# Expert tiles written straight to the output by indirect writes, with the residual and the second bias added on the way

## The chip, the cores and the metric

The kernel runs on one core of a Trainium2 chip. The metric is the device time of one execution in microseconds (us). The core has TensorE (PE; its weight loads are listed as PEld), VectorE (DVE), ScalarE (ACT), GpSimd (POOL) and SyncE (SP). SyncE only issues DMAs here. GpSimd issues the indirect DMAs, which scatter or gather 128 rows by 128 row numbers.

## The reference, cut to what matters

Two transformer layers run one after the other on x of shape (2, 1024, 256), that is 2048 tokens, with a context of 77 rows per batch. Each layer is a cross-attention with a residual and then a feed-forward part. The first layer's part is a block of its own: causal self-attention with 16 heads, and a mixture of 8 experts of which every token takes 2, at most 320 tokens an expert. The second layer's part is the one that the change touches most. Every token goes to exactly one of 8 experts, and its own value is added:

```python
x = x + _L1_ffn_ref(x, Wg, bg, W1, b1, W2, b2)
# in it, for the token's expert e = argmax(x @ Wg + bg), on the normalised x:
#   h = relu(x @ W1[e] + b1[e])      (256 -> 1024)
#   y = h @ W2[e] + b2[e]            (1024 -> 256)
```

The call is made on the layer norm of x, and the result is added to x itself (the residual). The output is x after that, (2, 1024, 256) in float32.

## The kernel before, in words

The 2048 tokens are 16 tiles of 128 rows (NT = 16), taken in 4 chunks of 4 tiles (NCH, CT). X holds the tokens with every residual that was added so far, H other rows of the same shape; both are in SBUF as 128 partitions x 16 x 256, as two tensors. The program is written engine by engine, and each engine runs its list in order; semaphores tie them together.

The stages in order: (1) entry and projections, chunk by chunk. For each chunk ScalarE casts a first (L747, `hi`) and a second (L751, `mid`) bfloat16 part of the queries and keys, GpSimd makes the third, and SyncE stores the three (L459, `send_parts`, 12 DMAs of 128 KB) to DRAM. (2) Head attention in NS = 8 groups; SyncE loads the parts back (L468) and, for each group, the rows of the maxima (L475, `load_max_rows`). GpSimd copies the values of a group (L633, `stage_v`) up to 3 groups ahead. (3) Output projection, routing and the first layer's experts; rows go to their experts through `xe_dram` and come back through `ye_dram` by indirect DMAs. (4) The second layer's cross-attention. (5) The second layer's experts.

`xe_dram`, `xs_dram` and one row of `ye_dram` must not hold stale bytes where no token is written. GpSimd sets a part of XF to zero at the very start (L592), and SyncE stores it over them by 12 DMAs in `clear` (L441 to L449). This stands in SyncE's list between the part stores of chunk 0 and of chunk 1.

Stage 5: every expert gets whole tiles of 128 slots, 23 tiles in all (NT1 = 16 + 8 - 1, 2944 slots). VectorE works out the slot of each token (L1312 to L1341). GpSimd scatters the 16 tiles of H, here the normalised tokens, to their slots in `xs_dram` (L695), 1024 B a row. Then tiles are processed in a loop, two buffers in turn. SyncE loads a tile (L566, `load_tile`); TensorE transposes it (L1829, `xT5`), ScalarE copies it out of PSUM (L872) and has placed the expert's first weights in W1C (L877, `place_w1`; W1C lies over H, so it waits for the scatters). TensorE multiplies (L1841, `h5`), VectorE adds the first bias with ReLU (L1349, eight pieces), TensorE multiplies by the second weights (L1849, `y5`), VectorE adds the second bias (L1356, `evac_y5`), and SyncE stores the tile to `ys_dram` (L570, `send_tile`). TensorE's order in a pass is `h5` of the next tile, `xT5` of the one after it, `y5` of this one. In SyncE's list the load of tile j + 2 stands behind the store of tile j - 1, which waits for its bias add.

After the last tile GpSimd gathers the rows of each token from `ys_dram` into H (L702, 16 indirect DMAs), VectorE adds them to X chunk by chunk (L1374), and SyncE stores each chunk (L586):

```python
pool.wait_ge(m5_out[0], 16 * ((NT1 + 1) // 2) + FIRST)
pool.wait_ge(m5_out[1], 16 * (NT1 // 2) + FIRST)
for t in range(NT):
    nc.gpsimd.indirect_dma_start(out=H[:, t, :], ..., in_=ys_dram, ...)
```

Of the kernel before, what the change touches and what calls it, by code (L numbers as in the profile page):

```python
# [34 lines left out]
def build_program(nc, x_in, ctxT_in, const_f_in, const_b_in, rope_in,  # L35
# [4 lines left out]
    f32, bf16 = mybir.dt.float32, mybir.dt.bfloat16  # L40
    i32, u32 = mybir.dt.int32, mybir.dt.uint32
    ALU, ACT, AX = mybir.AluOpType, mybir.ActivationFunctionType, mybir.AxisListType
    ds = bass.ds

    P = 128
    B, S, D = x_in.shape
    KC = D // P
    NT = B * S // P
    CT = 4
    CW = CT * P  # L50
    CPB = S // CW
    NCH = B * CPB
# [18 lines left out]
    SLOTS0 = E * CAP  # L71
    F1 = w1_in.shape[2]
    FC1 = F1 // P
    NT1 = NT + E - 1
    SLOTS1 = NT1 * P
    BUFS = 3
# [5 lines left out]
    with ctx:  # L82
        def sb(name, shape, dt=f32):
            return ctx.enter_context(nc.sbuf_tensor(name, shape, dt))

        def sem(name):
            return ctx.enter_context(nc.semaphore(name))
# [4 lines left out]
        qk_dram = nc.dram_tensor("qk_dram", (2, NS, PARTS, 2, 32, S), bf16, kind="Internal").ap()  # L92
        xe_dram = nc.dram_tensor("xe_dram", (SLOTS0, D), f32, kind="Internal").ap()
        ye_dram = nc.dram_tensor("ye_dram", (SLOTS0 + 1, D), f32, kind="Internal").ap()
        xs_dram = nc.dram_tensor("xs_dram", (SLOTS1, D), f32, kind="Internal").ap()
        ys_dram = nc.dram_tensor("ys_dram", (SLOTS1, D), f32, kind="Internal").ap()


        X = sb("X", [P, NT, D])
        H = sb("H", [P, NT, D])  # L100
        XF = sb("XF", [P, NT, D])
        CF = sb("CF", [P, const_f_in.shape[1]])
        CB = sb("CB", [P, const_b_in.shape[1]], bf16)
# [79 lines left out]
        c2 = Carve(after_v)  # L183
        PB = c2((2, GH, CW))
        VS = c2((BUFS, S // P, GH, VW))
        YT = c2((2, CW))
        RY = c2((CT, GH))

        ST = sb("ST", [P, CT, 6])
        MV = sb("MV", [P, CT, 2])  # L190
# [2 lines left out]
        R3 = (R2, RSTD)  # L193
        R1S1, VE12 = (SM[:, n:n + 2, :].rearrange("p a t -> p (a t)") for n in (6, 8))
        LG = sb("LG", [P, NT, E])

        ZERO = XF[:, 0:4, :].rearrange("p a d -> p (a d)")

        PS = ctx.enter_context(nc.psum_tensor("PS", [P, 8, 512], f32))

# [56 lines left out]
        def units(k, nxt, lead, do, half=None):  # L257
# [4 lines left out]
            for u in range(u0, u1):  # L262
                if k < MSTG and nxt:
                    do(1, u)
                if k >= MSTG and lead:
# [115 lines left out]
        B2B = c5((E, D))  # L381
# [10 lines left out]
        XS5 = c5f((2, D))  # L392
        XT5 = c5f((2, KC, P))
        HT5 = c5f((2, FC1, P))


        W1C = [H[:, 8 * n:8 * n + 8, :].rearrange("p t d -> p (t d)").rearrange("p (k f) -> p k f", k=KC) for n in range(2)]
        assert KC * F1 == 8 * D
        ld_b1, ld_b2, s_b1T = sem("ld_bias1"), sem("ld_bias2"), sem("bias1_columns")
        m5_out = [sem(f"p5_rows_out{n}") for n in range(2)]  # L400
        ld_xs = [sem(f"ld_xs{n}") for n in range(2)]
        s_gat5 = [sem(f"gathered5_{c}") for c in range(NCH)]
        (r5_sel, r5_pos, r5_cnt, r5_idx, s_scat5, m5_w, m5_xT, m5_xTs, m5_h, m5_hs, m5_y, m5_ys, s_fin, s_out) = (
            sem("p5_" + n) for n in ("sel", "pos", "count", "idx", "scattered", "w1_placed", "xT", "xTs", "h", "hs",
                                     "y", "ys", "final", "stored"))
        hT5_ps = [PS[:, 2 * n:2 * n + 2, :].rearrange("p a (f n) -> p (a f) n", f=4) for n in range(2)]
        xT5_ps = PS[:, 6, 0:KC * P].rearrange("p (k n) -> p k n", k=KC)
        y5_ps = PS[:, 7, 0:D]
# [5 lines left out]
        FIRST = 1  # L414
# [9 lines left out]

        @block.sync
        def _(sp):
            for primed in (m5_out[0], m5_out[1]):
                sp.sem_inc(primed, FIRST)
            x_rows = x_in.rearrange("b (t p) d -> p (b t) d", p=P)
            sp.dma_start(X[:, 0:CT], x_rows[:, 0:CT]).then_inc(ld_x, 16)  # L430
            sp.dma_start(CF[:], const_f_in).then_inc(ld_c, 16)
# [9 lines left out]
            def clear():  # L441

                sp.wait_ge(s_zero, 1)
                for dram, n in ((xe_dram, SLOTS0), (xs_dram, SLOTS1)):
                    for r0 in range(0, n, 4 * P):
                        m = min(4, (n - r0) // P)
                        sp.dma_start(dram[r0:r0 + m * P].rearrange("(a p) d -> p a d", p=P),
                                     ZERO[:, 0:m * D].rearrange("p (a d) -> p a d", a=m)).then_inc(s_fill, 16)
                sp.dma_start(ye_dram[SLOTS0:SLOTS0 + 1], ZERO[0:1, 0:D]).then_inc(s_fill, 16)  # L449

            def send_parts(c):

# [22 lines left out]
                sp.dma_start(QT[QROWS:AROWS, n].rearrange("p h (i t) -> p (h i) t", t=P), MT[0:PARTS * 32, :]).then_inc(s_mrow, 16)  # L475

            send_parts(0)
            clear()
            for c in range(1, CPB):
                send_parts(c)  # L480
            sp.wait_ge(s_qkst, 16 * 12 * CPB)
# [7 lines left out]
                send_parts(c)  # L489
            load_max_rows(0, 0)  # L490
            sp.wait_ge(s_qkst, 16 * 12 * NCH)
            for s in range(NS):
                if s + 1 < NS:
                    load_max_rows(s + 1, (s + 1) % BUFS)
                if s + BUFS < NS:
                    sp.wait_ge(s_sT, 2 * NSTG * (s + 1))
                    load_qk(s + BUFS, s % BUFS)
# [64 lines left out]
            sp.dma_start(B2B, b2_in.partition_broadcast(P)).then_inc(ld_b2, 16)  # L562
            sp.wait_ge(s_scat5, 16 * NT)

            def load_tile(j, n):
                sp.dma_start(XS5[:, n], xs_dram[ds(j * P, P)]).then_inc(ld_xs[n], 16)  # L566

            def send_tile(j, n):
                sp.wait_ge(m5_ys, j + 1 + FIRST)
                sp.dma_start(ys_dram[ds(j * P, P)], YB5[:, n]).then_inc(m5_out[n], 16)  # L570

            load_tile(0, 0)
            load_tile(1, 1)
            with sp.Fori(0, (NT1 - 3) // 2) as it:
                for n in range(2):
                    j = 2 * it + n
                    sp.wait_ge(m5_xT, j + 1)
                    load_tile(j + 2, n)
                    send_tile(j, n)
            sp.wait_ge(m5_xT, NT1 - 2)  # L580
            load_tile(NT1 - 1, 0)
            for j in range(NT1 - 3, NT1):
                send_tile(j, j % 2)
            for c in range(NCH):
                sp.wait_ge(s_fin, c + 1)
                sp.dma_start(out.rearrange("b (t p) d -> p (b t) d", p=P)[:, c * CT:(c + 1) * CT], X[:, c * CT:(c + 1) * CT, :]).then_inc(s_out, 16)  # L586
            sp.wait_ge(s_out, 16 * NCH)

        @block.gpsimd
        def _(pool):  # L590
            chain = Chain(pool, s_chp)
            nc.gpsimd.memset(ZERO, 0.0).then_inc(s_zero, 1)  # L592
            pool.wait_ge(ld_c, 32)
            def rstd(c):
                pool.wait_ge(s_var, c + 1)
# [38 lines left out]
                                      VB[:, s].rearrange("p t (h d) -> p t h d", h=GH)).then_inc(s_vst, 1)  # L634

            for s in range(NS):
                if s >= BUFS:
                    pool.wait_ge(s_y, 2 * (s - BUFS + 1))
                stage_v(s, s % BUFS)
# [53 lines left out]
            pool.wait_ge(r5_idx, 1)  # L693
            for t in range(NT):
                nc.gpsimd.indirect_dma_start(out=xs_dram, out_offset=bass.IndirectOffsetOnAxis(ap=IDX5[:, t:t + 1], axis=0),  # L695
                                             in_=H[:, t, :], in_offset=None, bounds_check=SLOTS1 - 1,
                                             oob_is_err=True).then_inc(s_scat5, 16)
            pool.wait_ge(s_scat5, 16 * NT)
            pool.wait_ge(m5_out[0], 16 * ((NT1 + 1) // 2) + FIRST)
            pool.wait_ge(m5_out[1], 16 * (NT1 // 2) + FIRST)  # L700
            for t in range(NT):
                nc.gpsimd.indirect_dma_start(out=H[:, t, :], out_offset=None, in_=ys_dram,  # L702
                                             in_offset=bass.IndirectOffsetOnAxis(ap=IDX5[:, t:t + 1], axis=0),
                                             bounds_check=SLOTS1 - 1, oob_is_err=True).then_inc(s_gat5[t // CT], 16)

        @block.scalar
        def _(act):
# [192 lines left out]
        def _(dve):  # L900
# [144 lines left out]

            dve.wait_ge(s_lo, NCH)
            dve.wait_ge(s_qkst, 16 * 12 * NCH)
            dve.wait_ge(s_fill, 16 * NFILL)

            def dve_step(s, b_, g, nxt, lead):  # L1050
                for k in range(NSTG):
# [291 lines left out]
            def expert_of(j):  # L1343
                return dve.value_load(TEI[0:1, ds(j, 1)], min_val=0, max_val=E - 1)

            def relu5(j, n, e):
                dve.wait_ge(m5_h, j + 1)
                for f in range(FC1):
                    last = nc.vector.tensor_scalar(HT5[:, n, f, :], hT5_ps[n][:, f, :], B1C[:, ds(e * FC1 + f, 1)], 0.0,  # L1349
                                                   ALU.add, ALU.max)  # L1350
                last.then_inc(m5_hs, 1)

            def evac_y5(j, n, it, e):
                dve.wait_ge(m5_y, j + 1 + FIRST)
                dve.wait_ge(m5_out[n], 16 * it + FIRST)
                nc.vector.tensor_tensor(YB5[:, n], y5_ps, B2B[:, ds(e, 1), :].squeeze(1), ALU.add).then_inc(m5_ys, 1)  # L1356

            dve.wait_ge(r5_idx, 2)
            dve.wait_ge(ld_b2, 16)
            relu5(0, 0, expert_of(0))  # L1360
            with dve.Fori(0, (NT1 - 3) // 2) as it:
                for n in range(2):
                    j = 2 * it + n
                    relu5(j + 1, 1 - n, expert_of(j + 1))
                    evac_y5(j, n, it, expert_of(j))
            relu5(NT1 - 2, 1, expert_of(NT1 - 2))
            evac_y5(NT1 - 3, 0, (NT1 - 3) // 2, expert_of(NT1 - 3))
            relu5(NT1 - 1, 0, expert_of(NT1 - 1))
            evac_y5(NT1 - 2, 1, (NT1 - 3) // 2, expert_of(NT1 - 2))
            evac_y5(NT1 - 1, 0, (NT1 - 1) // 2, expert_of(NT1 - 1))  # L1370
            for c in range(NCH):
                dve.wait_ge(s_gat5[c], 16 * CT)
                xc = X[:, c * CT:(c + 1) * CT, :]
                nc.vector.tensor_tensor(xc, xc, H[:, c * CT:(c + 1) * CT, :], ALU.add).then_inc(s_fin, 1)  # L1374

        @block.tensor
        def _(pe):
# [575 lines left out]
```

## Time and profile before

| | |
|---|---|
| median of three runs | 1244.65 us (1239.31 to 1251.5) |
| profiled execution | time 1246.8 us, span 1245.0 us, mean granted TensorE clock 0.812 |
| busy share of the span | PE 72%, PEld 49%, DVE 44%, ACT 25%, POOL 15% |
| DMA | 83.59 MB, mean 67 GB/s |

The span runs from the first to the last instruction of the profiled execution; the time is what the runs report. A busy share is a mean over all stages. A row of the timeline gives the start, the duration, the engine, the line, the operation, the tensors (out <- in, by the name of the whole buffer: `XF` and `XB` are large buffers in which the stage's tiles lie, `REG` likewise) and in brackets how long the engine was idle before it and what ended that. SPq is SyncE's DMA issue.

### The profile page before, as it was taken

How to read it: one execution, taken by the hardware profiler on the slowest of the kernel's cores; microseconds unless marked ns; L12 is line 12 of the kernel's file. 1: busy time of each engine (PE TensorE's matmuls, PEld its weight loads, DVE VectorE, ACT ScalarE, POOL GpSimd, SP SyncE). 2: the span in 40 equal slices, each digit the busy share in tenths (PEclk: the TensorE clock that was granted, in tenths of full speed). 3: DMA queues.
4: the chain of work that ended last, by engine and by line, in shares of the span. 5: the costliest groups of instructions: out<-in, count | busy, mean ns of one | idle time of the engine just before them, and what ended most of it. 6: DMA issues, size and time to landing. Idle time of an engine off the chain costs nothing. (4 is left out here: it accounts for less than half of the span.)

```text
span 1245.0 us, 15739 instructions
## 1 busy us (share of the span) xinstructions
PE 897.4 (72%) x5333; PEld 616.2 (49%) x5334; DVE 549.3 (44%) x1359; ACT 316.5 (25%) x431; POOL 190.0 (15%) x151
## 2 busy tenths in 40 slices
PE   4887771988598889864313994489889727999990
PEld 3555410333233343453202773267777627999980
DVE  2455580777576775234540110358454222333331
ACT  1122201444344445410000110133233103223310
POOL 0143604000000000000063002334010040000005
PEclk8576855999889999975556998689788557999995
DMA  5007651022302300360012343331000061111104
GB/s 174 1 19 219 124 125 53 1 52 53 53 1 52 53 2 15 89 279 1 0 57 92 127 137 95 110 97 34 1 1 1 1 224 36 37 38 34 34 27 138
DMA packets 60045, 83.59 MB, mean 67 GB/s; under 512 B 9687, under 2 KB 50012, under 8 KB 58201
## 3 DMA queue, kind: packets, MB, share of 16 engines
q1 hardware_dynamic: 52569, 69.26, 19.7%
q0 software_dynamic: 4608, 10.99, 2.9%
q10 hardware_dynamic: 2816, 2.62, 0.6%
q8 instruction: 36, 0.59, 0.2%
q14 instruction: 16, 0.13, 0.0%
HBM read 58.13 MB, written 25.95 MB: 68 GB/s over the span
## 5 line engine op out<-in xcount | busy, mean ns | idle before, releaser
L1003 DVE TENSOR_REDUCE REG<-PS 128x1 f32<-128x512 f32 (+3 forms) x304 | 189.9, 658 | 105.1 <-PE PS L1485 90.3
L780 ACT ACTIVATE REG<-PS 128x1024 f32<-128x1024 f32 (+1 forms) x192 | 145.5, 808 | 171.5 <-PE PS L1500 131.2
L1482 PE MATMUL PS<-XB,REG 96*128 96x512 bf16 (+3 forms) x384 | 120.3, 360 | 43.2 <-DVE REG L1003 28.5
L1497 PE MATMUL PS<-REG,XB 99*128 99x512 bf16 (+3 forms) x384 | 93.8, 335 | 29.1 <-DMA REG<-REG 28.5
L1482 PEld LDWEIGHTS PS<-XB,REG 96*128 96x128 bf16 x384 | 38.9, 101 | 133.3 <-DVE REG L1003 104.0
L1349 DVE TENSOR_SCALAR XF<-PS,XB 128x128 f32<-128x128 f32 x184 | 49.7, 343 | 98.6 <-PE PS L1841 98.6
L1841 PEld LDWEIGHTS PS<-XF,H 128*128 128x128 f32 x736 | 88.1, 197 | 2.8 <-issue 1.7
L1841 PE MATMUL PS<-XF,H 128*128 128x128 f32 x736 | 88.5, 280 | 1.1 <-ACT XF L872 1.1
L1849 PE MATMUL PS<-REG,XF 128*128 x368 | 84.8, 383 | 1.3 <-DVE XB L1356 0.9
L1510 PE MATMUL PS<-REG 128*32 128x512 f32 (+3 forms) x768 | 82.4, 502 | 0.0
L1849 PEld LDWEIGHTS PS<-REG,XF 128*128 128x128 f32 x368 | 68.0, 190 | 11.5 <-issue 1.9
L1497 PEld LDWEIGHTS PS<-REG,XB 99*128 99x128 bf16 x384 | 37.0, 100 | 64.6 <-issue 31.3
L1205 DVE TENSOR_SCALAR REG<-PS 128x1280 f32<-128x1280 f32 x8 | 11.9, 1491 | 104.0 <-PE PS L1674 104.0
L877 ACT ACTIVATE H<-REG 128x2048 f32 x23 | 43.9, 1910 | 49.4 <-DMA xs_dram<-H,XB 36.8
L1485 PE MATMUL PS<-CB 128*128 128x128 bf16 x256 | 54.5, 239 | 0.0
L1500 PE MATMUL PS<-CB 128*128 128x128 bf16 x256 | 50.4, 225 | 0.0
L662 POOL DMA_INDIRECT REG<-ye_dram,REG x32 | 33.0, 1032 | 109.1 <-DMA ye_dram<-REG 100.0
L1779 PEld LDWEIGHTS PS<-XB,XF 128*128 128x128 f32 x320 | 47.1, 218 | 4.8 <-issue 1.3
L1730 PE MATMUL PS<-XB,REG 128*128 128x308 f32 (+2 forms) x128 | 43.5, 489 | 6.7 <-DVE XB L1266 4.5
L1779 PE MATMUL PS<-XB,XF 128*128 128x34 f32 (+1 forms) x320 | 48.1, 296 | 0.0
L702 POOL DMA_INDIRECT H<-ys_dram,XB x16 | 16.8, 1049 | 190.3 <-DMA ys_dram<-XB 185.7
L1683 PE MATMUL PS<-REG 128*128 128x256 f32 (+1 forms) x192 | 44.6, 385 | 1.0 <-issue 1.0
(249 smaller groups left out, 1310.5 us busy)
## 6 DMA issues: line engine op xcount, KB each, us to landing
REG<-w_dram SPq DMA_DIRECT2D x16, 1024.0 KB, 11.7
qk_dram<-REG SPq DMA_DIRECT2D x48, 128.0 KB
REG<-w1e_dram SPq DMA_DIRECT2D x8, 512.0 KB, 3.6
REG<-w2e_dram SPq DMA_DIRECT2D x8, 512.0 KB, 3.5
REG<-qk_dram SPq DMA_DIRECT2D x8, 384.0 KB, 5.0
XB<-qk_dram SPq DMA_DIRECT2D x8, 384.0 KB, 6.8
XF<-xs_dram SPq DMA_DIRECT2D x23, 128.0 KB, 2.0
ys_dram<-XB SPq DMA_DIRECT2D x23, 128.0 KB, 1.7
```

The costliest lines, as they stand in the source:

```text
L780: nc.scalar.activation(PB[:, k % 2, 2 * pair:2 * pair + 2, q0:CW], s_ps[pair][:, :, q0:CW], ACT.Exp, scale=0.25).then_inc(s_sfree, 1)
L1003: last = nc.vector.reduce_max(MXP[:, h0:h0 + nh, i, int(not masked)], src, AX.X)
L1349: last = nc.vector.tensor_scalar(HT5[:, n, f, :], hT5_ps[n][:, f, :], B1C[:, ds(e * FC1 + f, 1)], 0.0, ALU.add, ALU.max)
L1482: last = nc.tensor.matmul(dst, QT[0:QROWS, n, h0 + h, i * P:(i + 1) * P], KT[0:QROWS, n, h0 + h, k0:k0 + w], start=True, stop=not masked)
L1485: last = nc.tensor.matmul(dst[:, w - P:w], identb, mask_q, start=False, stop=True)
L1497: last = nc.tensor.matmul(dst, KT[0:AROWS, n, hh, j * P:(j + 1) * P], QT[0:AROWS, n, hh, c * CW + q0:(c + 1) * CW], start=True, stop=not m ...
L1500: last = nc.tensor.matmul(dst[:, 0:P], identb, mask_k, start=False, stop=True)
L1510: last = nc.tensor.matmul(PS[VW * h:VW * (h + 1), 6, q0:CW], VS[:, n, j, h, :], PB[:, k % 2, h, q0:CW], start=(j == 0), stop=(j == CT * (c ...
L1683: last = nc.tensor.matmul(ye_ps[0:w, t, :], HTE[:, n, f, t * P:t * P + w], W2E[:, n, f, :], start=(f == 0), stop=(f == FC0 - 1))
L1779: last = nc.tensor.matmul(o4f_ps[:, h0 * HW:h1 * HW], PT4[:, j, :], VBD[:, c // CPB, j, 0:h1 - h0, :].rearrange("p h n -> p (h n)"), start ...
L1841: last = nc.tensor.matmul(hT5_ps[n][:, f, :], W1C[n][:, k, f * P:(f + 1) * P], XT5[:, n, k, :], start=(k == 0), stop=(k == KC - 1))
L1849: last = nc.tensor.matmul(y5_ps, HT5[:, n, f, :], W2S[:, ds(at, 1), f, :].squeeze(1), start=(f == 0), stop=(f == FC1 - 1))
```

## The change

X and H become two parts of one tensor, ROWS, whose rows are 520 words long: 256 of H, 256 of X and 8 that hold the token's number. The scatter of stage 5 writes the whole row of 2080 B, so `xs_dram` holds for each slot the normalised token, its residual and its number. The slots without a token keep the fill value, whose number is far beyond the last token. In the loop SyncE loads the normalised part of a tile (1024 B a row) and, apart from it, residual and number (1056 B a row). VectorE adds the second bias to the residual, and then the product to that. GpSimd writes the tile with an indirect DMA straight to the rows of the output that the numbers name; numbers out of bounds are left out. `ys_dram`, the 16 gathers, the four adds and the four output stores are gone. Buffer clearing moves: GpSimd makes the fill after its third copy of values in head attention, and SyncE's `clear` now stands behind the last part store and the first group's maxima.

The diff, cut to its core:

```diff
-        xs_dram = nc.dram_tensor("xs_dram", (SLOTS1, D), f32, kind="Internal").ap()
-        ys_dram = nc.dram_tensor("ys_dram", (SLOTS1, D), f32, kind="Internal").ap()
-        X = sb("X", [P, NT, D])
-        H = sb("H", [P, NT, D])
+        xs_dram = nc.dram_tensor("xs_dram", (SLOTS1, 2 * D + 8), f32, kind="Internal").ap()
+        RW = 2 * D + 8
+        ROWS = sb("ROWS", [P, NT, RW])
+        H, X, IDS = ROWS[:, :, 0:D], ROWS[:, :, D:2 * D], ROWS[:, :, 2 * D:RW].bitcast(i32)
...
+        FILL = c2((4, RW))
+        XR5 = c5f((2, RW - D))
...
         def clear():
             sp.wait_ge(s_zero, 1)
+                for r0 in range(0, SLOTS1, 4 * P):
+                    m = min(4, (SLOTS1 - r0) // P)
+                    sp.dma_start(xs_dram[r0:r0 + m * P].rearrange("(a p) d -> p a d", p=P), FILL[:, 0:m, :]).then_inc(s_fill, 16)
...
             send_parts(0)
-            clear()
             for c in range(1, CPB):
...
             load_max_rows(0, 0)
             sp.wait_ge(s_qkst, 16 * 12 * NCH)
+            clear()
             for s in range(NS):
...
+            for j in range(2):
+                load_z(j)
+                load_residual(j)
+            for j in range(NT1 - 2):
+                sp.wait_ge(m5_xT, j + 1)
+                load_z(j + 2)
+                if j:
+                    sp.wait_ge(s_outr[(j - 1) % 2], 16 * ((j - 1) // 2 + 1))
+                    load_residual(j + 1)
...
-            nc.gpsimd.memset(ZERO, 0.0).then_inc(s_zero, 1)
+            nc.gpsimd.iota(IDS, [[P, NT], [0, RW - 2 * D]], 0, 1)
...
             for s in range(NS):
+                if s == BUFS:
+                    chain(nc.gpsimd.memset(FILL, 0.0))
+                    nc.gpsimd.memset(FILL[:, :, 2 * D:RW], 1.0).then_inc(s_zero, 1)
...
                 nc.gpsimd.indirect_dma_start(out=xs_dram, ...
-                                             in_=H[:, t, :], in_offset=None, bounds_check=SLOTS1 - 1,
+                                             in_=ROWS[:, t, :], in_offset=None, bounds_check=SLOTS1 - 1,
...
+            for j in range(NT1):
+                n = j % 2
+                pool.wait_ge(m5_ys, j + 1 + FIRST)
+                nc.gpsimd.indirect_dma_start(out=out_rows, out_offset=bass.IndirectOffsetOnAxis(ap=XR5[:, n, D:D + 1].bitcast(u32), axis=0),
+                                             in_=YB5[:, n], in_offset=None, bounds_check=B * S - 1,
+                                             oob_is_err=False).then_inc(s_outr[n], 16)
...
-            dve.wait_ge(s_fill, 16 * NFILL)
...
+            def residual_b2(n, it, e):
+                dve.wait_ge(ld_xr5[n], 16 * (it + 1))
+                chain(nc.vector.tensor_tensor(XR5[:, n, 0:D], XR5[:, n, 0:D], B2B[:, ds(e, 1), :].squeeze(1), ALU.add))
+            def evac_y5(j, n, it, first=False):
                 dve.wait_ge(m5_y, j + 1 + FIRST)
-                dve.wait_ge(m5_out[n], 16 * it + FIRST)
-                nc.vector.tensor_tensor(YB5[:, n], y5_ps, B2B[:, ds(e, 1), :].squeeze(1), ALU.add).then_inc(m5_ys, 1)
+                if not first:
+                    dve.wait_ge(s_outr[n], 16 * it)
+                nc.vector.tensor_tensor(YB5[:, n], y5_ps, XR5[:, n, 0:D], ALU.add).then_inc(m5_ys, 1)
```

For each tile VectorE now runs `relu5` of the next tile, `residual_b2` and `evac_y5` of this one.

## Rows read from the trace of the kernel before

**Rows 1.** Busy time by stretch (us, count, granted clock, DMA share, GB/s).

```profile
1034.00:1213.00 179.00, 174.94 (x1148) 160.39 (x1148) 59.42 (x207) 50.88 (x46) 0.00 (x0) 0.98 0.10 32
1213.00:1245.00 32.00, 0.00 (x0) 0.00 (x0) 4.90 (x4) 0.00 (x0) 16.79 (x16) 0.57 0.44 135
```

**Rows 2.** The chain that ended last, its end (start, us, what).

```profile
1212.48 0.43 DVE XB L1356
1212.93 1.68 DMA ys_dram<-XB
...
1238.89 1.23 DVE X L1374
```

**Rows 3.** Instructions grouped by line, 1213 to 1245 us (count, busy, mean ns).

```profile
L702 POOL DMA_INDIRECT H<-ys_dram,XB x16 | 16.8, 1049 | 190.3 <-DMA ys_dram<-XB 185.7 <-issue 4.6
```

**Rows 4.** Waits of SyncE, 1200 to 1245 us (total, times, longest).

```profile
SPq L82 <- DMA out_dram<-X: 2.6, 1, 2.6
```

**Rows 5.** Timeline of the expert loop, 1105 to 1122 us.

```profile
1109.80 0.42 DVE L1356 TENSOR_TENSOR XB<-PS,XB 128x256 f32<-128x256 f32 x1 [2.03 <-PE PS L1849]
...
1117.11 0.42 DVE L1356 TENSOR_TENSOR XB<-PS,XB 128x256 f32<-128x256 f32 x1 [1.68 <-PE PS L1849]
...
1118.60 0.34 SPq L566 DMA_DIRECT2D XF<-xs_dram  x1
...
1120.57 0.44 PE L1829 MATMUL PS<-CF,XF 128*128 128x128 f32 x2
```

**Rows 6.** Waits from 850 us on, TensorE for the tile load.

```profile
PEld PS L1829 <- DMA XF<-xs_dram: 3.0, 11, 0.4
```

**Rows 7.** Landing times of the 16 scatters to the slots (line 695).

```profile
DMA to landing us min/median/max: 2.4/2.8/6.3
```

**Rows 8.** Timeline: the last index cast and the first scatter.

```profile
1008.34 0.17 DVE L1332 CAST XB<-XB 128x16 uint32<-128x16 f32 x1
...
1009.44 1.08 POOL L695 DMA_INDIRECT xs_dram<-H,XB  x1 [18.54 <-DVE XB L1332]
```

**Rows 9.** The chain that ended last, at the last scatter.

```profile
1028.82 2.43 DMA xs_dram<-H,XB
```

**Rows 10.** Busy time by stretch, around the clearing (last two: DMA share, GB/s).

```profile
105.00:110.00 5.00, 2.52 (x12) 2.53 (x12) 3.62 (x8) 0.76 (x2) 1.21 (x1) 0.50 1.04 350
...
125.00:130.00 5.00, 5.00 (x22) 3.84 (x21) 3.64 (x8) 0.23 (x1) 4.55 (x2) 1.00 0.27 93
...
150.00:155.00 5.00, 4.23 (x24) 3.25 (x23) 2.56 (x5) 1.12 (x4) 4.86 (x2) 1.00 1.08 154
```

**Rows 11.** Timeline of SyncE's DMA issues.

```profile
98.21 8.68 SPq L447 DMA_DIRECT2D xe_dram<-XF  x5
...
116.55 17.23 SPq L459 DMA_DIRECT2D qk_dram<-REG  x12
140.39 0.33 SPq L468 DMA_DIRECT2D REG<-qk_dram  x1
...
249.54 0.75 SPq L475 DMA_DIRECT2D REG<-REG  x1
```

**Rows 12.** Timeline of ScalarE, TensorE and GpSimd before head attention.

```profile
110.38 1.90 ACT L747 ACTIVATE REG<-REG 128x2048 bf16<-128x2048 f32 x1
...
123.33 1.90 ACT L751 ACTIVATE REG<-REG 128x2048 bf16<-128x2048 f32 x1
...
188.03 1.91 ACT L747 ACTIVATE REG<-REG 128x2048 bf16<-128x2048 f32 x1 [32.94 <-DMA qk_dram<-REG]
...
211.48 0.58 PE L1497 MATMUL PS<-REG,XB 99*128 99x512 bf16 x1 [27.99 <-DMA REG<-REG]
...
213.63 1.72 POOL L633 COPY REG<-REG 128x512 f32<-128x512 f32 x3
```

**Rows 13.** Timeline of the start.

```profile
6.61 1.04 POOL L596 TENSOR_TENSOR SM<-SM,CF 128x4 f32<-128x4 f32 x1 [4.92 <-DVE SM L913]
...
19.48 1.09 PE L1405 MATMUL PS<-CF,REG 128*128 128x128 f32 x8 [0.69 <-ACT REG L716]
```

More of the change, by code:

```diff
@@ L195, in build_program @@
         LG = sb("LG", [P, NT, E])
-        ZERO = XF[:, 0:4, :].rearrange("p a d -> p (a d)")
         PS = ctx.enter_context(nc.psum_tensor("PS", [P, 8, 512], f32))
@@ L394, in build_program @@
         HT5 = c5f((2, FC1, P))
-        W1C = [H[:, 8 * n:8 * n + 8, :].rearrange("p t d -> p (t d)").rearrange("p (k f) -> p k f", k=KC) for n in range(2)]
-        assert KC * F1 == 8 * D
+        XR5 = c5f((2, RW - D))
+        ROWF = ROWS[:].rearrange("p t d -> p (t d)")
+        W1C = [ROWF[:, n * KC * F1:(n + 1) * KC * F1].rearrange("p (k f) -> p k f", k=KC) for n in range(2)]
         ld_b1, ld_b2, s_b1T = sem("ld_bias1"), sem("ld_bias2"), sem("bias1_columns")
-        m5_out = [sem(f"p5_rows_out{n}") for n in range(2)]
         ld_xs = [sem(f"ld_xs{n}") for n in range(2)]
-        s_gat5 = [sem(f"gathered5_{c}") for c in range(NCH)]
-        (r5_sel, r5_pos, r5_cnt, r5_idx, s_scat5, m5_w, m5_xT, m5_xTs, m5_h, m5_hs, m5_y, m5_ys, s_fin, s_out) = (
+        ld_xr5 = [sem(f"ld_residual_rows{n}") for n in range(2)]
+        s_outr = [sem(f"p5_output_rows{n}") for n in range(2)]
+        (r5_sel, r5_pos, r5_cnt, r5_idx, s_scat5, m5_w, m5_xT, m5_xTs, m5_h, m5_hs, m5_y, m5_ys) = (
             sem("p5_" + n) for n in ("sel", "pos", "count", "idx", "scattered", "w1_placed", "xT", "xTs", "h", "hs",
-                                     "y", "ys", "final", "stored"))
+                                     "y", "ys"))
         hT5_ps = [PS[:, 2 * n:2 * n + 2, :].rearrange("p a (f n) -> p (a f) n", f=4) for n in range(2)]
@@ L426, in _ @@
         def _(sp):
-            for primed in (m5_out[0], m5_out[1]):
-                sp.sem_inc(primed, FIRST)
             x_rows = x_in.rearrange("b (t p) d -> p (b t) d", p=P)
@@ L443, in clear @@
                 sp.wait_ge(s_zero, 1)
[L444 to L449, printed above, removed]
+                for r0 in range(0, SLOTS0, 4 * P):
+                    m = min(4, (SLOTS0 - r0) // P)
+                    sp.dma_start(xe_dram[r0:r0 + m * P].rearrange("(a p) d -> p a d", p=P), FILL[:, 0:m, 0:D]).then_inc(s_fill, 16)
+                for r0 in range(0, SLOTS1, 4 * P):
+                    m = min(4, (SLOTS1 - r0) // P)
+                    sp.dma_start(xs_dram[r0:r0 + m * P].rearrange("(a p) d -> p a d", p=P), FILL[:, 0:m, :]).then_inc(s_fill, 16)
+                sp.dma_start(ye_dram[SLOTS0:SLOTS0 + 1], FILL[0:1, 0, 0:D]).then_inc(s_fill, 16)
             def send_parts(c):
@@ L563, in _, with load_z, load_residual @@
             sp.wait_ge(s_scat5, 16 * NT)
[L565 to L587, printed above, removed]
+            xs_tiles = xs_dram.rearrange("(j p) d -> j p d", p=P)
+            def load_z(j):
+                sp.dma_start(XS5[:, j % 2], xs_tiles[j, :, 0:D]).then_inc(ld_xs[j % 2], 16)
+            def load_residual(j):
+                sp.dma_start(XR5[:, j % 2], xs_tiles[j, :, D:RW]).then_inc(ld_xr5[j % 2], 16)
+            for j in range(2):
[7 more added lines that the diff above has]
+                    load_residual(j + 1)
+            j = NT1 - 3
+            sp.wait_ge(s_outr[j % 2], 16 * (j // 2 + 1))
+            load_residual(j + 2)
+            sp.wait_ge(s_outr[0], 16 * ((NT1 + 1) // 2))
+            sp.wait_ge(s_outr[1], 16 * (NT1 // 2))
         @block.gpsimd
@@ L695, in _ @@
                 nc.gpsimd.indirect_dma_start(out=xs_dram, out_offset=bass.IndirectOffsetOnAxis(ap=IDX5[:, t:t + 1], axis=0),
-                                             in_=H[:, t, :], in_offset=None, bounds_check=SLOTS1 - 1,
+                                             in_=ROWS[:, t, :], in_offset=None, bounds_check=SLOTS1 - 1,
                                              oob_is_err=True).then_inc(s_scat5, 16)
[L698 to L704, printed above, removed]
+            out_rows = out.rearrange("b s d -> (b s) d")
+            for j in range(NT1):
[4 more added lines that the diff above has]
+                                             oob_is_err=False).then_inc(s_outr[n], 16)
         @block.scalar
@@ L1351, in relu5 @@
                 last.then_inc(m5_hs, 1)
-            def evac_y5(j, n, it, e):
+            def residual_b2(n, it, e):
+                dve.wait_ge(ld_xr5[n], 16 * (it + 1))
+                chain(nc.vector.tensor_tensor(XR5[:, n, 0:D], XR5[:, n, 0:D], B2B[:, ds(e, 1), :].squeeze(1), ALU.add))
+            def evac_y5(j, n, it, first=False):
                 dve.wait_ge(m5_y, j + 1 + FIRST)
-                dve.wait_ge(m5_out[n], 16 * it + FIRST)
-                nc.vector.tensor_tensor(YB5[:, n], y5_ps, B2B[:, ds(e, 1), :].squeeze(1), ALU.add).then_inc(m5_ys, 1)
+                if not first:
+                    dve.wait_ge(s_outr[n], 16 * it)
+                nc.vector.tensor_tensor(YB5[:, n], y5_ps, XR5[:, n, 0:D], ALU.add).then_inc(m5_ys, 1)
             dve.wait_ge(r5_idx, 2)
@@ L1360, in _ @@
             relu5(0, 0, expert_of(0))
-            with dve.Fori(0, (NT1 - 3) // 2) as it:
+            for n in range(2):
+                relu5(n + 1, 1 - n, expert_of(n + 1))
+                residual_b2(n, 0, expert_of(n))
+                evac_y5(n, n, 0, first=True)
+            with dve.Fori(1, (NT1 - 3) // 2) as it:
+                chain.enter(it - 1, 2)
                 for n in range(2):
@@ L1364, in _ @@
                     relu5(j + 1, 1 - n, expert_of(j + 1))
[L1365 to L1374, printed above, removed]
+                    residual_b2(n, it, expert_of(j))
+                    evac_y5(j, n, it)
+            chain.leave((NT1 - 3) // 2 - 1)
+            for j in range(NT1 - 3, NT1):
+                if j + 1 < NT1:
+                    relu5(j + 1, (j + 1) % 2, expert_of(j + 1))
+                residual_b2(j % 2, j // 2, expert_of(j))
+                evac_y5(j, j % 2, j // 2)
         @block.tensor
```

## Prediction, made before the change was run

> **What bounds the kernel now.** I read the time by stage first. Between 1034 and 1213 us TensorE is busy 174.94 of 179 us: the last expert layer is bound by its matmuls. In the 32 us after it TensorE does nothing, and 16 GpSimd instructions and four VectorE adds are all that runs [rows 1]. The end of the chain of waits says what that tail is. The last tile's bias add begins at 1212.48; its 128 KB store to the scratch rows follows, and the last thing the chain holds is an add that begins at 1238.89 [rows 2]. Between the two lie 16 indirect gathers of 1.05 us each [rows 3], then a store of the output for which SyncE waits 2.6 us [rows 4]. None of it runs beside a matmul, so the tail is paid in full.
>
> **The change part by part.**
>
> *The tail.* Before: the last bias add ends at 1212.91 (1212.48 + 0.43 [rows 2]) and the span at 1245.0, so 32.1 us. The 16 gathers, four adds, four output stores and 23 scratch stores go. After: the last addition stays, of the same shape, and then one indirect write has to start, land and be waited for. From VectorE's signal to an indirect write's start: index cast done at 1008.51, first scatter at 1009.44, 0.93 us [rows 8]. From start to landing: 2.43 us for the last scatter of before, also 128 rows of 1 KB into DRAM [rows 9]. What lies behind the last landing stays: last add done 1240.12, plus a SyncE issue of 0.35 and the 2.6 us wait gives 1243.1 [rows 2, 4, 5], so 1.9 us to 1245.0. Sum 0.93 + 2.43 + 1.9 = 5.3 us. **Gain 26.8 us.**
>
> *The 23 writes inside the loop.* Each tile's indirect write must land before SyncE loads the residual two tiles on, and that tile's row load stands behind this wait on SyncE. Now the row load stands behind the previous tile's store: it is issued at 1118.60, after an addition that ended at 1117.53, and its transposes start at 1120.57 [rows 5]; in 11 of the 23 tiles TensorE waits for it, 3.0 us in all [rows 6]. After, it hangs on the tile before that, whose addition ended at 1110.22 [rows 5]: + 0.93 (start of the write) + 2.43 (landing) + 0.6 and 0.9 (SyncE wakes, issues the residual load, then this one, the spacing from 1117.53 over the store to 1118.60 taken generously) + 1.97 (1118.60 to 1120.57) = 1117.0. Needed at 1120.3 (1120.57 less the mean wait of 3.0 / 11 [rows 6]), so 3.3 us are spare and the 11 waits go. Bounds 0 and 3.0; I take the upper, since nothing else in the loop is late: **gain 3.0 us**. GpSimd is idle in this stage [rows 1], so 23 issues of about 1.05 us cost nothing there. The Trainium skill ("DMA: Bandwidth & Descriptors", Rules for kernel authors) speaks against this step: for bandwidth it wants transfers of 1 MiB and more, and with the fit of the same page (Anatomy of one DMA: 2.0 us plus bytes over 436 GB/s) 23 writes in a row are an estimated 53 us where the four large stores would be 13. By that rule the change would lose more than the tail gives; the time it leads to is rival A. The trace has small writes already: the 128 KB store lands in 1.68 us and only the last of 23 is in the chain [rows 2].
>
> *Residual plus second bias, on VectorE.* 23 additions of 128x256, all operands in SBUF, and a wait of VectorE on itself. Nearest row: the 0.42 us bias add of the same shape [rows 5]. They stand between the eight ReLU pieces and the output addition, where VectorE idles 1.68 us for the matmul [rows 5]. Hidden; without cover, 23 x 0.42 = 9.7 us. Behind that wait stand this tile's output addition and, through it, the second product of the next tile, a whole tile later.
>
> *The scatter before the loop.* Still 16 GpSimd issues, 1.29 us apart (1009.44 to 1028.82 [rows 8, 9]), but each row is 2080 B, not 1024 B. ScalarE places the first weights only after the last lands. Bytes: 266 KB per 1.29 us, 206 GB/s, under the 350 GB/s that the same engines moved in the clearing [rows 10]. Landing of the last grows by 135 KB at 350 GB/s, **0.4 us**. If the issue itself grew with the bytes it would be +16 us (below); the rows have one row length only, and an issue writes 128 row addresses in either case, so I take the low end.
>
> *Clearing moved.* Its 12 DMAs leave SyncE's queue ahead of the second chunk's part stores: from 98.21 to 116.55 they hold SyncE, while ScalarE had that chunk's first parts ready at 112.28 [rows 11, 12]. At most 4.3 us, at least nothing. The other two thirds of the stores (1.05 MB) can't start before ScalarE's second cast ends at 125.23 [rows 12]; at 93 GB/s [rows 10] they take 11.3 us and, like a load, about 2 us to land: 138.5. The loads that wait for them start at 140.39 [rows 11]. So about **1.9 us** is the clearing's. It carries on: the loads fill the DMA engines (share 1.08 at 150 [rows 10]), the next stores queue behind them, ScalarE waits 32.9 us for those, and the head attention's first product at 211.48 waits for a load behind them [rows 12].
>
> In its new place GpSimd fills 2080 elements after the three copies that end at 215.35 (1.72 us for 3 x 512 elements [rows 12], so 2.3 us), ahead of a fourth copy that is not due until the first head group is done. SyncE then issues 12 DMAs of 8.74 MB (2.62 + 2944 x 2080 B). At 350 GB/s, the clearing's own rate [rows 10], they end at 217.7 + 25.0 = 242.7. Behind them on SyncE is the load of the next head group's maxima, issued at 249.54 [rows 11]: 6.8 us spare, cost 0.
>
> *The start.* An iota of 128 elements per partition replaces GpSimd's memset. GpSimd idles 4.92 us before its next work [rows 13]. By the 1.04 us for four elements there (0.26 each) the iota could take 33 us, ending near 34 where the first transposes run at 19.48 [rows 13]: bounds 0 and +17 us. I take 0, as the 2080-element fill estimate above shows simple GpSimd writes far cheaper than that power. Wider rows of X and H change strides only; cost 0.
>
> *Sum.* -26.8 - 3.0 - 1.9 + 0.4 = -31.3 us. The profiled execution has a span of 1245.0 and a time of 1246.8, so 1213.7 and 1215.5; it is 0.2% above the median of the three runs, 1244.65, which becomes 1213.4. I predict **1213 us**.
>
> **The rivals.**
>
> *A: the two-tile round through the write binds; slower.* Write, landing, residual load and row load form a round of two tiles. It fits until the landing exceeds 2.43 + 3.3 = 5.7 us. The scatters landed in 2.4 to 6.3 us, median 2.8, the long ones beside weight loads [rows 7]; in the loop the DMA share is 0.10 [rows 1]. To be 1% slower than before it must lose 31.3 + 12.4 = 43.7 us in some 10.5 rounds, 4.2 us each, so a landing of 9.9 us. At 10 us: about 1213 + 10.5 x 4.3 = 1258. Chance 4%. This is where the Trainium skill's rule on small transfers (the page named above) would show.
>
> *B: the clearing is late in head attention.* At 154 GB/s, the lowest rate with full engines [rows 10], 8.74 MB need 56.8 us, to 274.5; the maxima's load is 25 us late, once: 1238. The nearest rows are the clearing's own at 350. Chance 6%.
>
> *C: GpSimd's issue grows with the row.* 1.05 x 2080/1024 adds 1.08 us to each of 16: +17 us, 1230. Chance 9%.
>
> *D: the residual additions reach the path* (VectorE late for TensorE): +9.7, 1223. Against it the 1.68 us of idle time. Chance 5%.
>
> *E: the start waits for the iota*: up to 1230. Chance 3%.
>
> **How the numbers follow.** Forecast 73%, the rivals 27%. Forecast's own band: the loop between 0 and 3.0, the clearing between 0 and 4.3, and the runs of before scatter by 6 us either way: 1205 to 1223. To hold 8 in 10 it must take in D and reach C: **1205 to 1230**. Under 1% is about what a measurement of this kernel can't tell from no change, so faster means below 1232.2: forecast, C, D, E and half of B, **0.92**; within 1%: the rest of B and a mild A, **0.05**; slower: **0.03**.
>
> **What would show it.** After the last addition about 5 us to the end, one indirect write among them; no TensorE wait for a row load inside the loop; 16 scatters 1.3 us apart; the clearing over before the second maxima load; the first head product some 1.9 us earlier. Wrong would be: scatters 2.3 us apart, output additions waiting for residual loads or for the write two tiles back, or TensorE waiting for the maxima rows of the second head group.

## The result, and the profile after

The changed kernel takes 1214.76 us (median of 4 runs, 1211.03 to 1216.9) against 1246.92 us for the kernel before on the same chip: a ratio of 0.974, 95% interval 0.970 to 0.979. The forecast was 1213 us, in a range of 1205 to 1230. The total is close, but two of its terms are each wrong by some 4 to 5 us, in opposite directions.

The profiled executions are 29.9 us apart in span, 1245.0 and 1215.1. Milestones that both traces have split this into four stretches:

| stretch | before | after | difference | forecast |
|---|---|---|---|---|
| start to the first scatter | 1009.44 | 1007.65 | -1.8 | -1.9 |
| first scatter to the first placing of weights | 22.77 | 23.11 | +0.3 | +0.4 |
| placing to the start of the last addition | 180.27 | 173.39 | -6.9 | -3.0 |
| start of the last addition to the end | 32.5 | 10.9 | -21.6 | -26.8 |

The starts before are in [rows 2, 8]; the placing of weights (ScalarE, 128x2048) begins at 1032.21 before and 1030.76 after. Busy time by stretch of the changed kernel (us, busy us and count of PE, PEld, DVE, ACT, POOL, then granted clock, DMA share, GB/s):

```profile
1032.50:1204.60 172.10, 169.64 (x1149) 159.09 (x1148) 67.14 (x230) 51.06 (x46) 21.60 (x22) 0.98 0.15 46
1204.60:1215.10 10.50, 0.00 (x0) 0.00 (x0) 0.00 (x0) 0.00 (x0) 0.98 (x1) 0.70 0.00 0
```

The expert loop is as full of matmuls as before [rows 1], GpSimd now has its 22 writes beside them, and the empty tail has shrunk from 32 us to 10.5. But the forecast had 5.3 us for that tail. The timeline of its last instructions, after:

```profile
1200.87 0.98 POOL L704 DMA_INDIRECT out_dram<-XB,XF  x1 [6.05 <-DVE XB L1362]
1204.15 0.42 DVE L1362 TENSOR_TENSOR XB<-PS,XF 128x256 f32<-128x256 f32 x1 [3.29 <-PE PS L1858]
1205.37 0.98 POOL L704 DMA_INDIRECT out_dram<-XB,XF  x1 [3.52 <-DVE XB L1362]
```

The last write starts 0.8 us after the end of the last addition (forecast 0.93), and lands about 2.1 us later. That is 1207.5, and the span ends at 1215.1. What fills the rest is in the waits of SyncE (total, times, longest), over the tail of the changed kernel,

```profile
SPq L82 <- PEq L82: 7.4, 1, 7.4
SPq L82 <- DMA out_dram<-XB,XF: 4.5, 1, 4.5
```

and in the instructions of the block's end, which all have the line of a helper, L82 (count, duration in ns, first and last start in us):

```profile
L82 POOLq DRAIN  x1: 9688/9688/9688, 1205.2 to 1205.2; - x1
L82 SPq COMPARE_BRANCH  x1: 38/38/38, 1207.5 to 1207.5; - x1
L82 SPq DRAIN  x1: 13/13/13, 1207.7 to 1207.7; - x1
L82 SPq EVENT_SEMAPHORE  x1: 17/17/17, 1215.0 to 1215.0; - x1
```

SyncE is through with its wait for the last landing at 1207.5, closes at 1207.7 and then stands 7.4 us. The wait list names TensorE's sequencer as the releaser, but that had finished by 1204.2; the only thing still running is GpSimd's DRAIN, from 1205.2 to 1214.9. (Where a list of waits names an engine that was long done, look for what ended last.) The same line of the kernel before:

```profile
L82 POOLq DRAIN  x1: 21337/21337/21337, 1223.4 to 1223.4; - x1
...
L82 SPq DRAIN  x1: 13/13/13, 1243.2 to 1243.2; - x1
```

There it ran to 1244.8, but beside the last gathers, adds and stores, so that only 1.6 us of it stuck out behind SyncE's own end at 1243.2.

### The profile page after: what moved, and what is told of

Its sections match the earlier page's. It is cut to its first block and busy times, and to the rows that moved or that the text cites. A ratio compares the mean times of both kernels' runs of the same rounds, so it can differ in the third digit from the quotient of the medians.

```text
span 1215.1 us, 15682 instructions
## 1 busy us (share of the span) xinstructions
PE 891.7 (73%) x5333; PEld 614.8 (51%) x5334; DVE 551.9 (45%) x1378; ACT 316.7 (26%) x431; POOL 197.2 (16%) x160
## 5 line engine op out<-in xcount | busy, mean ns | idle before, releaser
L1850 PEld LDWEIGHTS PS<-XF,ROWS 128*128 128x128 f32 x736 | 88.0, 196 | 2.8 <-issue 1.7
L1850 PE MATMUL PS<-XF,ROWS 128*128 128x128 f32 x736 | 88.3, 280 | 1.1 <-ACT XF L874 1.1
L879 ACT ACTIVATE ROWS<-REG 128x2048 f32 x23 | 44.0, 1912 | 49.6 <-DMA xs_dram<-ROWS,XB 37.0
L704 POOL DMA_INDIRECT out_dram<-XB,XF x23 | 22.6, 982 | 155.8 <-DVE XB L1362 155.8
```

The source lines that it names most:

```text
L1850: last = nc.tensor.matmul(hT5_ps[n][:, f, :], W1C[n][:, k, f * P:(f + 1) * P], XT5[:, n, k, :], start=(k == 0), stop=(k == KC - 1))
```

## The experiments

### Who holds the end: GpSimd's closing drain taken off

Theory: the block ends when GpSimd's own closing drain is over, and without it the end follows the last landing directly. SyncE's two waits for the landings of all output writes stay, so everything is in DRAM before the end. One word changes, in the changed kernel and, as a cross-check, in the kernel before:

```diff
-        block = ctx.enter_context(nc.Block())
+        block = ctx.enter_context(nc.Block(no_gpsimd_drain=True))
```

The changed kernel with it:

> The changed kernel, with one word altered: the program's closing barrier no longer makes GpSimd finish with a drain of its DMA queue (SyncE still waits for every output write to land). Theory: the end of the changed kernel is set by that drain, which lasted 9.69 us after the last indirect write was issued, while SyncE had seen the last landing 7.4 us before the end; then the last addition should be followed by the end after about 3.6 us instead of 10.9, and the time should fall by 7 us, from 1214.8 to about 1208, ratio to the kernel before about 0.968. Rival: the last microseconds are a fixed cost of ending any program after its last DMA; then about 1215 again and 10 to 11 us from the last addition to the end.

Measured: 1210.52 us (4 runs), ratio to before 0.971 (0.965 to 0.977); span 1208.2. The last addition starts at 1204.39, so 3.8 us to the end instead of 10.9. The waits of SyncE over the same stretch of this kernel:

```profile
SPq L82 <- DMA out_dram<-XB,XF: 4.5, 1, 4.5
SPq L82 <- PEq L82: 0.2, 1, 0.2
```

The wait for the landing is unchanged, and the 7.4 us behind it have become 0.2, so a fixed cost of ending any program is excluded. The kernel before with the same word:

> The kernel before with the same one-word change of its closing barrier. Theory: there the drain ran from 1223.4 to 1244.8, hidden behind the gathers, adds and stores except for its last part; SyncE was done at 1243.2, so 1.5 us are to be had, not 7, and the stretch from the last output store's landing to the end should shrink from 1.8 to about 0.3 us. Rival (fixed cost at the end): that stretch stays at 1.8 us.

Measured: 1246.58 us in a single run, span 1244.5. Here only the end is of use, and not the total. In SyncE's waits

```profile
SPq L82 <- DMA out_dram<-X: 2.6, 1, 2.6
SPq L82 <- PEq L82: 0.2, 1, 0.2
```

the first is that of [rows 4], and the second was 1.7 us with the drain, so the rival is excluded. Of the 1.9 us that the prediction put "behind the last landing", 1.5 were the visible end of a drain that ran all along.

### What sets the drain's length

In the changed kernel, GpSimd itself waits for the last two writes before it reaches the end of the block:

```diff
                                             in_=YB5[:, n], in_offset=None, bounds_check=B * S - 1,
                                             oob_is_err=False).then_inc(s_outr[n], 16)
+            pool.wait_ge(s_outr[0], 16 * ((NT1 + 1) // 2))
+            pool.wait_ge(s_outr[1], 16 * (NT1 // 2))
```

> The changed kernel, but GpSimd itself waits for the last two writes to land before it reaches the end of the block; SyncE's wait stays. It asks what sets the length of GpSimd's closing drain. Theory S (it starts a fixed piece of work when GpSimd gets there): in the changed kernel it lasted 9.69 us from 1205.2; started only at the last landing (about 1207.6) it would end near 1217, so some 13.3 us from the start of the last addition to the end of the span, not 10.95. Theory L (it ends a fixed time after the last write was issued or landed, whenever GpSimd gets there): the end does not move, 10.95 us. Theory N (it does no more than wait for the writes, with some slack): it becomes short, and the end comes some 4 to 5 us after the last addition starts.

Measured: 1213.1 us in a single run, span 1211.3; the last addition starts at 1199.08, so 12.2 us to the end. The end of the block:

```profile
L82 SPq COMPARE_BRANCH  x1: 38/38/38, 1202.4 to 1202.4; - x1
...
L82 POOLq DRAIN  x1: 8478/8478/8478, 1202.6 to 1202.6; - x1
```

All writes have landed by 1202.4 and nothing else runs, and the drain still takes 8.5 us. So it does not wait for the data (theory N). Nor does it count from the last write (theory L): it ends 8.7 us after the last landing and 9.8 after the end of the last issue (1200.30 + 0.98), where the changed kernel has 7.4 and 8.5. Theory S is the nearest, with a smaller size than it gave. In the changed kernel the drain is on record from 1205.2, but GpSimd's own issue of the last write runs until 1206.35 (1205.37 + 0.98), and from there to 1214.9 it is 8.5 us again. So the two runs fit a fixed piece of work that starts when GpSimd has nothing left of its own. The last gather in the kernel before:

```profile
1235.84 1.01 POOL L702 DMA_INDIRECT H<-ys_dram,XB  x1 [0.30 <-issue]
```

From the end of its issue to 1244.8 it is 7.9 us, so the length is not quite the same in both programs. What the drain does in this time, and whether its length depends on the number of indirect DMAs, was not tried.

### The loop: the row load alone, ahead of the store

Only SyncE's order in the loop of the kernel before changes; scratch rows, gathers, adds and output stores stay.

```diff
+            sp.wait_ge(m5_xT, 1)
+            load_tile(2, 0)
...
-                    sp.wait_ge(m5_xT, j + 1)
-                    load_tile(j + 2, n)
+                    sp.wait_ge(m5_xT, j + 2)
+                    load_tile(j + 3, 1 - n)
...
-            sp.wait_ge(m5_xT, NT1 - 2)
-            load_tile(NT1 - 1, 0)
```

> The kernel before, with one change in SyncE's list: the load of tile j + 3 is issued ahead of the store of tile j, so no row load stands behind a store that waits for the bias add; the tail is as it was. Theory: the whole gain inside the loop comes from this; the tile period falls from 7.55 to 7.25 us, no transpose waits for a row load, and the stretch from the first weights placed to the last bias add shrinks by 6 to 7 us (the changed kernel's shrank by 6.9), time about 1240. Rival 1 (the sum of the prediction): 3 us, the listed waits only, period 7.4. Rival 2: the gain came from the new layout or the new order on VectorE; then 0 and a period of 7.55.

Measured: 1238.76 us (10 runs) against 1244.8, ratio 0.9957 (0.9926 to 0.9988). From the first placing of weights to the last addition it takes 173.2 us where the kernel before takes 180.3: the whole 7.1 us, with nothing else of the change. Its chain of waits in the loop (start, us, what):

```profile
1157.12 0.22 PE PS L1829 x2
1157.34 3.46 PE PS L1849 x16
1160.79 3.57 PE PS L1841 x32
1164.36 0.22 PE PS L1829 x2
```

It is TensorE alone, 7.24 us a tile. The chain of the changed kernel has the same pieces, to the hundredth:

```profile
1159.88 0.22 PE PS L1838 x2
1160.10 3.46 PE PS L1858 x16
1163.55 3.57 PE PS L1850 x32
1167.12 0.22 PE PS L1838 x2
```

The stretch from placing to last addition falls into two groups over all profiled kernels: 180.3, 180.8 and 180.7 us in those whose row load stands behind the store, 172.9 to 173.4 in those where it does not. The gain in the loop comes from this order alone; a gain of only the 3 us that the prediction took (rival 1) and a gain by the layout or by VectorE's order (rival 2) are both excluded. In the kernel before, the chain goes through the row load every second tile; its transposes, products and the load, from one late load to the next:

```profile
1105.51 0.44 PE PS L1829 x2
1105.94 3.59 PE PS L1849 x16
1109.53 3.57 PE PS L1841 x32
1113.10 0.34 PE PS L1829 x2
1113.44 3.51 PE PS L1849 x16
...
1118.60 1.93 DMA XF<-xs_dram
...
1120.57 0.44 PE PS L1829 x2
```

Between the last product and the load stand the bias add, its store and SyncE's waking (1116.96 to 1118.60).

### The clearing alone, moved

In the kernel before, `clear` and its fill go to the new place, with rows of the old width and a buffer of their own:

```diff
+        ZERO = c2((4 * D,))
-        ZERO = XF[:, 0:4, :].rearrange("p a d -> p (a d)")
...
             send_parts(0)
-            clear()
...
+            clear()
             for s in range(NS):
...
-            nc.gpsimd.memset(ZERO, 0.0).then_inc(s_zero, 1)
...
             for s in range(NS):
+                if s == BUFS:
+                    nc.gpsimd.memset(ZERO, 0.0).then_inc(s_zero, 1)
...
-            dve.wait_ge(s_fill, 16 * NFILL)
```

> The kernel before with the clearing alone moved to head attention (a buffer of its own for the zeros, rows as narrow as before). Theory: the second chunk's stores no longer queue behind the clearing; from the second cast of that chunk (ScalarE's second bfloat16 part) to the first load that waits for its stores 16.3 us instead of 17.1, and everything up to the first head product 0.8 to 1.9 us earlier; nothing waits for the clearing in its new place. Rival 1: the clearing cost nothing where it was; 17.1 us stay and the 2.6 us by which head attention began earlier in the changed kernel are its matmul clock alone (1.2 us of it lay before the clearing). Rival 2: in its new place the clearing delays the second head group; a wait of the first head product of that group would appear.

Measured: 1252.52 us in a single run, span 1250.7, mean granted clock 0.809. As a total it says nothing for the move: its first scatter comes at 1014.80, and 235.9 us later it ends, as the kernel before does (235.6). What the move gave or took must be read inside its own stage. The second cast of chunk 1 and the first load of the parts, by the timeline of this kernel:

```profile
121.95 1.90 ACT L751 ACTIVATE REG<-REG 128x2048 bf16<-128x2048 f32 x1
...
138.23 0.36 SPq L467 DMA_DIRECT2D REG<-qk_dram  x1
```

That is 16.28 us from one to the other. With the clearing in its old place the profiled kernels show 17.06 [rows 11, 12], 17.49 and 16.47, with it in the new one 16.20 to 16.30 in all six. So the clearing is worth 0.2 to 1.3 us there, 0.8 by the means (17.01 against 16.25). Nothing waits for it in its new place: between 211 and 262 us no wait of TensorE is for a load (rival 2).

### The changed kernel and the one without the drain, side by side

> The changed kernel once more, unaltered, so that the version without GpSimd's closing drain can be set against it on one chip. Expected: 1215 us, ratio to before 0.974.

> The changed kernel without GpSimd's closing drain, beside the unaltered one on the same chip. Theory (the drain holds the end for 7.2 us): 1208 us, 0.6% under the unaltered one, ratio to before about 0.968. Rival (what the span lost in one profiled run is given back in the time around it): the two medians within 2 us of each other.

Measured on one chip, five runs each: the changed kernel 1215.28 us, ratio to before 0.9761 (0.9734 to 0.9788); without GpSimd's closing drain 1211.26 us, ratio 0.9702 (0.9675 to 0.9728). The intervals do not meet. From the last addition to the end the two profiled executions take 10.9 and 3.8 us, so the drain adds 7.1 us to the end, as in the first experiment. The totals agree only roughly: the medians differ by 4.0 us, the ratios by 0.6%, about 7 us. The rival, medians within 2 us, is excluded. Five runs do not give the size more closely, as the work ahead of the tail wanders by several us from one execution to the next: the first scatter comes at 1005.81 in the one profiled execution and at 1010.59 in the other. The version without the drain is the fastest kernel here.

## Why the prediction came out as it did

**The tail: the step that failed is "what stays behind the last landing, 1.9 us".** The gap from VectorE's signal to the write (0.8 measured, 0.93 forecast) and the landing (2.1 to 2.4, 2.43) were right; the mechanism, that one write takes the place of 16 gathers, four adds and four stores, is what happened. But behind the landing there were 7.6 us, not 1.9. In the trace of before a GpSimd drain of 21.3 us already stood in full; its end showed as a wait of SyncE of 1.7 us, and I took that visible remainder as the whole cost of ending. When the work that covered the drain went, 5.7 us more of it came out. Of the residual addition the prediction asked what it would cost without cover; it did not ask that of the end of the program.

**The loop: the term was mis-sized, 3.0 against 6.9.** It lies outside the bounds of 0 and 3.0 that were given for it. The cause was right, as the reordering alone shows. The size came from 11 listed waits of the weight load [rows 6], and such a list counts only the time in which the engine shows nothing. Between 1034 and 1213 us TensorE had idled 4.1 us (179.00 - 174.94 [rows 1]), and in the shorter stretch of after it idles 2.5 (172.10 - 169.64): 1.6 us of the gain. The other 5.3 stood in instructions recorded as busy. In the chains of waits shown above, the two transposes behind a late row load take 0.44 us, and 0.22 now; the matmuls of `y5` behind them take 3.59, and 3.46 now; and the tile between two late ones was not clean either, with 0.34 and 3.51. A pair of tiles took 15.06 us (transposes at 1105.51 and 1120.57 in the chain of before) against 14.49 now, 0.57 us apart, 6.6 over 23 tiles. Why these pieces were longer was not tried. The timelines show one difference: now the weight load of the transposes starts 0.11 us ahead of their first matmul (1108.89 and 1109.00), and in the kernel before it started with it (1105.50 and 1105.51, 1113.00 and 1113.00). The Trainium skill ("Perfetto Trace Analysis", Tensor Engine Instruction (MATMUL, LD_WEIGHTS)) says that the profiler works out the end of a TensorE instruction from its size rather than seeing it; the rows here agree in so far as the lost time is found in the distance between starts and not in the waits.

**The 23 writes cost nothing, so rival A fell.** Their landings and those who waited, in the changed kernel (line 704):

```profile
L704 POOL DMA_INDIRECT out_dram<-XB,XF x23: 977/982/985, 1049.0 to 1205.4; - x23
...
DMA to landing us min/median/max: 2.1/2.4/2.4
```

By the prediction's sum the round through the write binds from a landing of 5.7 us on, and the slowest took 2.4. TensorE's waits in the loop hold none for a row load any more. The path itself was forecast rightly: an addition ends at 1106.21, its write starts at 1107.01, the row load behind it on SyncE is issued at 1109.78 and the transposes that use it start at 1116.24. For one write the fit of the Trainium skill ("DMA: Bandwidth & Descriptors", Anatomy of one DMA), which is for DMAs that GpSimd issues, gives an estimated 2.3 us, and the median landing of 2.4 agrees. The prediction's 13 us for SyncE's four stores were worked out by the same fit, and no run shows them. The 53 us were 23 such writes in a row; here 22 of the 23 lay beside matmuls, and only the last was paid.

**The residual addition is hidden, so rival D fell.** In the changed kernel, the idle time of VectorE before the output addition, and what ended it (us, times):

```profile
L1362 DVE TENSOR_TENSOR XB<-PS,XF x23: 423/425/426, 1047.7 to 1204.2; 128x256 f32<-128x256 f32 x23
its engine sat idle before it (us, times) until:
  PE PS L1858: 17.6, 13
  issue: 10.0, 9
  DVE XF L1356: 0.9, 1
```

Some 1.2 us a tile (28.5 over 23) are still idle behind the 0.41 us addition. This list names TensorE in 13 tiles only, but in the timeline the second product ends 0.1 to 0.2 us before the output addition in all 23 tiles, and the residual addition 0.9 us or more before it. One of the nine that have no name in the list:

```profile
1109.22 3.62 PE L1858 MATMUL PS<-REG,XF 128*128 x16
...
1111.41 0.42 DVE L1356 TENSOR_TENSOR XF<-XF,XB 128x256 f32<-128x256 f32 x1
...
1112.93 0.42 DVE L1362 TENSOR_TENSOR XB<-PS,XF 128x256 f32<-128x256 f32 x1 [1.11 <-issue]
```

So no output addition came late by the residual addition.

**The wider scatter: right, so rival C fell.** First and last of the 16, and the placing of weights that waits for them, after:

```profile
1007.65 1.08 POOL L696 DMA_INDIRECT xs_dram<-ROWS,XB  x1 [18.41 <-DVE XB L1333]
...
1027.04 0.98 POOL L696 DMA_INDIRECT xs_dram<-ROWS,XB  x1 [0.30 <-issue]
...
1030.76 1.91 ACT L879 ACTIVATE ROWS<-REG 128x2048 f32 x1 [37.02 <-DMA xs_dram<-ROWS,XB]
```

The issues are 1.29 us apart as before [rows 8, 9], with twice the bytes, and the placing follows the last by 3.72 us instead of 3.39: + 0.33 where 0.4 was forecast. The median landing went from 2.8 [rows 7] to 5.6 us, but only the last one is waited for.

**The clearing: 0.8 instead of 1.9, and its sign could not be read.** In its new place it is over before SyncE's next load is due, so rival B fell. SyncE's issues in the changed kernel:

```profile
214.86 4.75 SPq L444 DMA_DIRECT2D xe_dram<-REG  x5
219.65 10.44 SPq L447 DMA_DIRECT2D xs_dram<-REG  x6
230.14 2.08 SPq L448 DMA_DIRECT2D ye_dram<-REG  x1
246.86 0.80 SPq L474 DMA_DIRECT2D REG<-REG  x1
```

The DMA engines were full until about 240 us (366 and 365 GB/s in the stretches 220 to 230 and 230 to 240; the forecast had 242.7 at 350 GB/s), and what SyncE waited for before the maxima's load at 246.86, 14.6 us long, was VectorE and not the clearing. But of the 1.9 us by which the loads came later than the sum of the stores had it, more than half was not the clearing's: without it 16.2 us remain from the cast to the loads, where 1.05 MB at 93 GB/s and a landing had given 15.2 (123.33 to 138.5). And the first head product came 2.7 us earlier (208.76 after 211.48), which looked like the forecast sign, but other kernels with the clearing in the old place have it at 209.21 and 209.62, and the changed one, once more, at 210.01. The first scatter lies between 1005.57 and 1009.97 in the three kernels with the old place, and between 1003.12 and 1014.80 in the six with the new one. So the -1.8 us in the first row of the table is no evidence for this step, near as it is to the forecast -1.9; the run-to-run wander of the stages ahead is larger, and what causes it no run here shows.

**The start: rival E fell.** GpSimd's iota of the row numbers, after:

```profile
0.83 0.28 POOL L590 IOTA ROWS<- 128x128 int32 x1 [0.40 <-POOLq L1951]
```

It takes 0.28 us, far from the upper bound of 33.

That the sum came out is luck: the errors nearly cancel, 5.2 us too much gain expected in the tail and 3.9 too little in the loop. The range was built from the bounds of the loop and the clearing, the scatter of the runs and the rivals. No rival occurred, the tail had no bounds, and the loop fell outside its own; the range held without naming either error.

## What to carry to other kernels

When a change cuts the tail of a program, look at the end instructions of every engine, not only at the chain: a GpSimd drain that was covered comes out, and where another engine already waits for all landings, the block can end without it (7.1 us of the tail here, 4.0 between the medians). When an engine that bounds a stage is restarted by a late load, price the restart by the distance between starts over a whole round, against a round without it, and not by the list of waits. And a sign that a forecast names should be larger than the wander of that milestone between runs, or be read inside its own stage.

## What the runs showed of the hardware beyond that

GpSimd's drain at the end of a block took 7.9 to 8.5 us after GpSimd's last own instruction in six profiled executions, of programs that had all issued indirect DMAs: 7.9 in the three that end with the gathers, 8.5 in the three that end with the writes. In one of the latter every write had landed before it began. An indirect write of 128 rows occupied GpSimd 0.98 us (median) whether a row had 1024 or 2080 bytes. In the scatter before the loop the bytes showed in the landing alone: its median is 2.8 to 3.1 us in the four traces with the short rows, and 5.5 to 5.7 in the five with the long ones.
